# Four more row tiles by SyncE's per-row fetches in a two-layer graph network

**Profiler page.** How to read it: one execution, slowest core, us unless ns; L and a number is a source line. 1 busy time by engine, 2 the same in 40 slices (tenths; PEclk the granted TensorE clock), 3 DMA queues, 4 the chain that set the end, 5 groups by cost and what they waited for, 6 DMA issues and landing times. The chain is left out here.

```text
span 4221.7 us, 41999 instructions
## 1 busy us (share of the span) xinstructions
PE 2259.9 (54%) x6940; PEld 1190.5 (28%) x6940; DVE 2710.8 (64%) x4198; ACT 1723.8 (41%) x1957; POOL 3159.9 (75%) x3324
## 2 busy tenths in 40 slices
PE   3777777777767776766623333333333333333345
PEld 1344444343433443433611111111111111111123
DVE  5555455545554544445547777877787777877896
ACT  2222222222222222222225555655565555655572
POOL 7777777777777777777777777777777777777775
PEclk8665676666666666555556665666666666666566
DMA  5445455544454454454134444444544444444452
GB/s 173 159 150 181 155 173 165 173 165 149 159 178 149 151 176 159 149 167 142 50 93 160 148 162 170 161 159 150 169 170 160 145 165 169 160 157 153 162 179 85
DMA packets 194922, 654.37 MB, mean 155 GB/s; under 512 B 72994, under 2 KB 78169, under 8 KB 180188
## 3 DMA queue, kind: packets, MB, share of 16 engines
q10 hardware_dynamic: 69641, 476.37, 30.2%
q0 software_dynamic: 106080, 162.38, 15.6%
q1 hardware_dynamic: 18931, 12.95, 1.0%
HBM read 379.26 MB, written 272.16 MB: 154 GB/s over the span
## 5 line engine op out<-in xcount | busy, mean ns | idle before, releaser
L970 POOL DMA_INDIRECT fetched<-tab,sources x1575 | 1490.0, 946 | 480.6 <-issue 480.6
L412 POOL DMA_INDIRECT h_src<-h_tab,sources x1566 | 1490.7, 952 | 477.9 <-issue 470.0
L1270 PE MATMUL zb_ps<-fetched,ident 128*128 128x496 f32 (+7 forms) x440 | 408.0, 1018 | 1026.3 <-DMA fetched<-tab,sources 1026.3
L446 PE MATMUL hw<-w_twice,soft 128*128 128x128 f32 x1612 | 522.6, 423 | 525.4 <-DVE msg L644 521.8
L619 DVE TENSOR_SCALAR zc<-z,b1h 128x512 f32<-128x512 f32 x248 | 161.4, 651 | 851.4 <-PE z L431 845.2
L446 PEld LDWEIGHTS hw<-w_twice,soft 128*128 128x128 f32 x1612 | 379.2, 291 | 896.7 <-issue 863.8
L516 ACT ACTIVATE lg<-zc 128x512 f32<-128x512 f32 x248 | 136.7, 551 | 1170.2 <-DVE zc L619 1029.2
L1135 DVE TENSOR_TENSOR_SCAN units<-mask,zb_ps 128x512 f32<-128x512 f32 (+7 forms) x220 | 255.6, 1162 | 403.2 <-PE zb_ps L1270 387.6
L448 PE MATMUL hw<-w_twice,edge 128*128 128x128 f32 x1612 | 467.3, 389 | 0.0
L1012 ACT ACTIVATE wt<-wt 128x496 f32<-128x496 f32 (+7 forms) x220 | 131.4, 597 | 767.2 <-DVE wt L1138 762.4
L1263 PE MATMUL zb_ps<-units,ident 128*128 128x496 f32 (+7 forms) x440 | 312.3, 803 | 243.1 <-DVE pw_ps L1139 237.3
(11 more groups left out here) (231 smaller groups left out, 3388.3 us busy)
## 6 DMA issues: line engine op xcount, KB each, us to landing
rbf<-in_rbf_t ACTq DMA_DIRECT2D x61, 1664.0 KB
s<-rows ACTq DMA_DIRECT2D x48, 1984.0 KB, 7.0
h_src<-h_tab SPq DMA_DIRECT2D x3840, 0.2 KB
fetched<-tab SPq DMA_DIRECT2D x3712, 0.5 KB
edge<-in_ef_t ACTq DMA_DIRECT2D x61, 832.0 KB, 7.9
s<-rows ACTq DMA_DIRECT2D x61, 832.0 KB, 4.5
v<-zeros ACTq DMA_DIRECT2D x61, 832.0 KB, 9.7
vin<-v ACTq DMA_DIRECT2D x48, 992.0 KB
```

The source lines that it names most:

```text
L412: nc.gpsimd.indirect_dma_start(g[k % 2][:, t, :], None, d.h1_tab, bass.IndirectOffsetOnAxis(m.sources[:, edge_at:edge_at + 1], 0)).then_in ...
L446: nc.tensor.matmul(out[:, at:at + P], soft[k % 2][:, col:col + P], m.w2_twice[:, :], start=(r == 0), stop=False, skip_group_check=True)
L970: nc.gpsimd.indirect_dma_start(g[k % G2][:, t, :], None, d.tab2, bass.IndirectOffsetOnAxis(m.sources[:, edge_at:edge_at + 1], 0)).then_inc ...
L1270: nc.tensor.matmul(out[:, :, 1:], m.ident[:, :], g[k % G2][:, 0:SIZES2[k], c].rearrange("p t c -> p c t"), start=False, stop=True, skip_gr ...
```

**Starting point.**

- time, median of 3 runs: 4213.47 us (4213.18 to 4214.17)
- the profiled execution: 4223.74 us, span 4221.7 us
- granted clock of TensorE, mean: 0.625
- busy: PE / DVE / ACT / POOL: 2259.9 / 2710.8 / 1723.8 / 3159.9 us
- busy share of the span: 54% / 64% / 41% / 75%
- DMA, mean: 155 GB/s

**Computes.**

```python
def _L0_gnn_ref(new_node, rbf, edge_f, src, dst, W1, b1, W2, b2, W3, b3):
    h = softplus_b05(rbf @ W1 + b1) @ W2 + b2
    edge_f_new = edge_f @ W3 + b3
    m = new_node[src] * h + edge_f_new
    return jax.ops.segment_sum(m, dst, num_segments=N)

def _L1_gnn_ref(features, W_lin, b_lin, W_out, b_out, src, dst):
    ef = jnp.concatenate([features[src], features[dst]], axis=-1)
    att = jax.nn.relu(ef @ W_lin.T + b_lin)
    mx = jax.ops.segment_max(att, dst, num_segments=n_nodes)
    ex = jnp.exp(att - mx[dst])
    den = jax.ops.segment_sum(ex, dst, num_segments=n_nodes)
    alpha = ex / den[dst]
    new_features = jax.ops.segment_sum(alpha * ef, dst, num_segments=n_nodes)
    return new_features @ W_out.T + b_out

h = jnp.maximum(_layernorm(x, axis=-1), 0.0)
x = x + _L0_gnn_ref(h, edge_attr_128, edge_attr_64, src, dst, ...)
h = jnp.maximum(_layernorm(x, axis=-1), 0.0)
x = x + _L1_gnn_ref(h, ..., src, dst)
```

**Change tried.** The last tile of softmax chunks 49 and 52 (23 and 14 tiles) joins the tiles that SyncE fetches by row, so that POOL leaves it out. The last tile of each of the two sets of last rows (node 48 of each partition) is fetched by SyncE too: of `s1` in the node phase and of `s2` at the end. Their byte offsets are worked out on VectorE (`last_at_i`), written to DRAM and read back as two rows (`last_at`). The sections at the end are 7 instead of 8, the last one of 5 tiles instead of 4 and 1, and the arrivals of both sets share the semaphores `agg_in`.

```diff
...
 SETUP_SECTIONS = [(0, 20), (20, 40), (40, NB)]
-END_SECTIONS = [(0, 8), (8, 16), (16, 24), (24, 32), (32, 40), (40, 44), (44, 48), (48, NB)]
+END_SECTIONS = [(0, 8), (8, 16), (16, 24), (24, 32), (32, 40), (40, 44), (44, NB)]
 QUADS = [(b, min(b + 4, NB)) for b in range(0, NB, 4)]
...
 FETCHED1 = [k for k in range(CHUNKS) if k % 2 and SIZES[k] == K]
-FETCHED2 = [k for k in range(CHUNKS2) if k % 5 in (1, 2, 4) and SIZES2[k] == K2]
+FETCHED2 = [k for k in range(CHUNKS2) if k % 5 in (1, 2, 4) and SIZES2[k] == K2] + [CHUNKS2 - 6, CHUNKS2 - 3]
+LAST = NB - 1
 BLOCKS = 4
...
     return [b0 <= b < b1 for b0, b1 in sections].index(True)
+def agg1_arrivals(n):
+    return min(SECTIONS[n][1], LAST) - SECTIONS[n][0] if n < len(SECTIONS) else 0
 class Chain:
...
                 fetch_rows(nc, sp, m.row_at1, i, d.h1_tab, g[k % 2][:, SIZES[k] - 1, :], s.fetched1_in[k % 2])
+            sp.wait_ge(s.last_at_ready, 2)
+            for r in range(2):
+                sp.dma_start(d.last_tab[r, :, :], m.last_at_i[:, r:r + 1]).then_inc(s.last_at_in, 16)
+            sp.wait_ge(s.last_at_in, 32)
+            sp.dma_start(m.last_at[:, :], d.last_tab.rearrange("r p o -> r (p o)")).then_inc(s.last_at_in, 16)
+            sp.wait_ge(s.last_at_in, 48)
             sp.wait_ge(s.rows1_stored, 16 * CHUNKS)
...
                 ch.then_wait(nc.vector.tensor_copy(m.last_i[:, :], m.tmp[:, :]))
+                for r, size in enumerate((4 * C, 8 * C)):
+                    nc.vector.tensor_scalar(m.last_at_i[:, r:r + 1], m.tmp[:, LAST:NB], float(size), None, ALU.mult).then_inc(s.last_at_ready, 1)
+                dve.wait_ge(s.last_at_ready, 2)
                 ch.then_wait(nc.vector.scalar_tensor_tensor(m.tmp[:, :], m.start[:, :], float(-SKIP), m.has[:, :], ALU.add, ALU.mult))
...
             for n, (b0, b1) in enumerate(SECTIONS[1:], 1):
-                for b in range(b0, b1):
+                for b in range(b0, min(b1, LAST)):
                     nc.gpsimd.indirect_dma_start(agg[:, b - EARLY, :], None, d.s1,
...
             sp.dma_start(wo2[:, :], d.wout_t[C:2 * C, :]).then_inc(s.wab_in, 16)
+            fetch_rows(nc, sp, m.last_at, 0, d.s1, agg[:, LAST - EARLY, :], s.last_in)
             for n, (b0, b1) in enumerate(SECTIONS):
...
                 part = slice(b0, b1)
-                dve.wait_ge(s.agg_in[n], 16 * (b1 - b0))
+                dve.wait_ge(s.agg_in[n], 16 * (min(b1, LAST) - b0))
+                if b1 > LAST:
+                    dve.wait_ge(s.last_in, 16 * P)
                 own = agg[:, b0 - EARLY:b1 - EARLY, :] if n else m.agg_early[:, :, :]
...
                     sp.wait_ge(s.q_ready, BLOCKS * (k - G2 + 1))
-                fetch_rows(nc, sp, m.row_at2, i, d.tab2, g[k % G2][:, K2 - 1, :], s.fetched2_in[k % G2])
+                fetch_rows(nc, sp, m.row_at2, i, d.tab2, g[k % G2][:, SIZES2[k] - 1, :], s.fetched2_in[k % G2])
             sp.wait_ge(s.max_stored, 16 * CHUNKS2)
             sp.wait_ge(s.rows2_stored, 16 * CHUNKS2)
+            fetch_rows(nc, sp, m.last_at, 1, d.s2, agg[:, LAST, :], s.last_in)
             out = d.out.rearrange("(p b) c -> p b c", b=NB)
...
             for n, (b0, b1) in enumerate(END_SECTIONS):
-                for b in range(b0, b1):
+                for b in range(b0, min(b1, LAST)):
                     nc.gpsimd.indirect_dma_start(agg[:, b, :], None, d.s2,
-                                                 bass.IndirectOffsetOnAxis(m.last_i[:, b:b + 1], 0)).then_inc(s.agg2_in[n], 16)
+                                                 bass.IndirectOffsetOnAxis(m.last_i[:, b:b + 1], 0)).then_inc(s.agg_in[n], 16)
         @block.scalar
...
                 own = agg[:, b0:b1, :]
-                dve.wait_ge(s.agg2_in[n], 16 * (b1 - b0))
+                if b0 < LAST:
+                    dve.wait_ge(s.agg_in[n], 16 * (agg1_arrivals(n) + min(b1, LAST) - b0))
+                if b1 > LAST:
+                    dve.wait_ge(s.last_in, 2 * 16 * P)
                 ch.then_wait(nc.vector.reciprocal(own[:, :, 0:C], own[:, :, 0:C]))
...
         self.row_at_ready = sem("row_at_ready")
+        self.last_at_ready = sem("last_at_ready")
+        self.last_at_in = sem("last_at_in")
+        self.last_in = sem("last_in")
         self.fetched1_in = [sem(f"fetched1_in{q}") for q in range(2)]
...
         self.found_ready = [sem(f"found_ready{q}") for q in range(2)]
-        self.agg2_in = [sem(f"agg2_in{n}") for n in range(len(END_SECTIONS))]
         self.x_in = [sem(f"x_in{n}") for n in range(len(SETUP_SECTIONS))]
-        self.agg_in = [sem(f"agg_in{n}") for n in range(len(SECTIONS))]
+        self.agg_in = [sem(f"agg_in{n}") for n in range(max(len(SECTIONS), len(END_SECTIONS)))]
 class Dram:
...
         self.h1_tab = nc.dram_tensor("h1_tab", [NODES_PAD, C], fp32).ap()
+        self.last_tab = nc.dram_tensor("last_tab", [2, P, 1], i32).ap()
         self.cnt_tab = nc.dram_tensor("cnt_tab", [NODES_PAD + 1, 1], fp32).ap()
...
         self.last_i = sb("last_i", [P, NB], i32)
+        self.last_at_i = sb("last_at_i", [P, 2], i32)
+        self.last_at = sb("last_at", [2, P], i32)
         self.start_i = sb("start_i", [P, NB], i32)
...
```

**Estimate beforehand.** The prediction had POOL, VectorE and SyncE take turns setting the end, with SyncE's row fetch deciding: 17 lost at chunk 52, minus 1.25, 1.25 and 1.2 gained, put as 4213.5 + 13.5 = 4227 us, 8 in 10 between 4217 and 4236.

**Effect.** The edit hardly moved the run time (+0.31%).

The kernel takes 4226.73 us (8 runs, 4225.33 to 4227.45) against 4213.88 us before (8 runs, 4213.18 to 4214.26): 12.85 us slower, ratio 1.0031 with a 95% interval of 1.0022 to 1.0039. The forecast was 4227 us.

A forecast was written before the change was run, and what follows sets the result against it.

The forecast's parts named there:

- The gate: Short softmax chunks: chunk 52's tile may not begin before chunk 49's last products, which end at 4054.33.
- The rate: SyncE's row fetch for chunk 52: 0.459 us a row, 60 us for the rows, about 2 us to land and first matmul.
- its 13.3 us: Whole kernel: net slowdown, 17 - 1.25 - 1.25 - 1.2 = 13.3 us, then added as 4213.5 + 13.5 = 4227 us.
- the term of 17 us: Before chunk 52: tile there near 4115 with the gather saved, VectorE's start today 4098.63; about 17 us lost.
- The tile of chunk 49: Short chunks: begins at 3966, lands near 4027 before VectorE's start at 4033.16, costs nothing, saves one gather of 1.25 us.
- The tile of the node phase: Node phase: one gather off POOL gains 1.25 us; the new fetch is wanted only for the last section.
- The end: End gathers: one fewer on POOL gains 1.25 us, one last section less about 1.2 us; fetch in just before POOL's last.

**Why the prediction was right, and which of its terms were not.**

**The main cause, in one line.** The kernel is 12.85 us slower because SyncE needs 56.3 us to fetch chunk 52's tile row by row and may not begin before chunk 49, the last user of the same buffer, is done with it; that leaves 44.3 us until VectorE wants the chunk, and VectorE idles 14.61 us before it. Shown from three sides: the kernel before with this tile alone took 14.79 us longer than before; the change without this tile took 3.10 us less than before; and the change with all four tiles, but with this one in a slot that is free earlier, took 3.22 us less than before. (Each is set against the kernel before in its own series.)

**The gate.** The forecast reasoned that the fetch of a tile may start only when the buffer's last user is done, and that for chunk 52 this is at the end of chunk 49's products. Right: the first index load came at 4043.4, with those products. With the tile in a slot that is free earlier the fetch began at 4023.8, while chunk 49's first scan came at 4030.25; the work was the same and the loss was gone.

**The rate.** The forecast took 60 us for 128 rows from a stretch in full chunks (0.459 us a row) and 2 us to land, 61.7 us from the products to the scan. Measured 58.6 us: the issues took 56.3 us. Rows do not go at one pace: in the trace after, 32 rows with their index load (2.1 to 2.2 us) took 12.5 to 13.0 us where the mean share of the DMA engines was 0.18 to 0.33, and 15.2 to 17.8 us where it was 0.51 to 0.63; chunk 49's tile took 60.8 us in all, and at the end, at a share of 0.19, 128 rows took 48.2 us plus one load. So 3.1 us of the forecast wait were too much. Another 0.6 us are in its sum, which says 17 us where its own times give 4115 - 4098.63 = 16.4 us (and its 13.3 us became 13.5 in the last step). With the tile saved before it, the term of 17 us measured 13.2 us (107.39 - 94.22, from chunk 48's first scan to chunk 52's).

**The tile of chunk 49.** Forecast: lands before it is wanted, saves 1.25 us. It did land in time: its issues end at 4015.7 and the chunk starts at 4022.23. That VectorE's wait before the chunk fell from 2.55 to 1.38 us shows little by itself, for this wait was 1.3 to 2.4 us in the six traces with the tile and 2.0 and 2.6 in the two without. The stretch says more, and bears the forecast out on average: from chunk 48's first scan to chunk 52's it was 94.22 us before, and 92.54 to 93.42 in the five kernels that have this tile and do not wait for chunk 52's, 0.8 to 1.7 us less and 1.3 on average.

**The tile of the node phase.** Forecast 1.25 us. Right: from the first gather of last rows to the gather of `open_row` it is 129.87 us instead of 131.14, and 129.84 to 129.89 in all six kernels that have it, 131.03 in the one other that does not.

**A gain that nobody forecast.** From chunk 52's first scan to the own-row gather it took 45.81 us instead of 46.65, where the forecast put nothing. It does not come from the lost time: in the kernel before with chunk 52's tile alone it was 46.70 us, and without chunk 52's and the end's fetches 45.63. All of it lies between the issue of the last store of `s` and the own-row gather that waits for it (4.2 or 4.3 us in the two traces without the tiles of chunk 49 and the node phase, 3.3 us in the six with them). Why that store lands sooner stays open. Without chunk 52's and the end's fetches the kernel was 3.41 us faster than before, this gain included.

**The end: the step that failed.** The forecast took it that POOL's row of gathers sets the end, so that one gather less gives 1.25 us, and added 1.2 us for one section less, 2.45 us in all; the stretch from the own-row gather (POOL's last ahead of the end gathers) to the end got 0.71 us longer (76.42 to 77.13). Three things were behind it. First, POOL sets the pace only up to section 4 (tiles 32 to 39; section 5 is 40 to 43, section 6 begins at 44): VectorE waited for gathers before each division of sections 0 to 4, and for none behind. In the kernel before, VectorE reached section 6's division at 4211.18, straight behind section 4's results (4210.84 to 4211.26), with no wait:

```profile
4145.28 0.94 POOL L976 DMA_INDIRECT own_row<-s,first_i  x1 [2.89 <-DMA s<-rows]
...
4198.85 3.35 DVE L1230 RECIPROCAL fetched<-fetched 128x512 f32<-128x512 f32 x1 [4.82 <-DMA fetched<-s,last_i]
...
4211.18 1.74 DVE L1230 RECIPROCAL fetched<-fetched 128x256 f32<-128x256 f32 x1
4214.83 0.54 DVE L1230 RECIPROCAL fetched<-fetched 128x64 f32<-128x64 f32 x1
```

The gather taken off POOL, of tile 48, had started at 4208.02, gathers took 2.5 us to land, and it was not wanted before 4214.83. So nothing waited for it. After, POOL's last gather started 61.1 us behind the own-row gather instead of 62.7, and VectorE came to section 6's division at 67.3 us instead of 65.9. Second, SyncE issues nothing else while it fetches rows: the first output store left at 4173.66 before and at 4197.93 after, behind the fetch, and three stores at once pushed section 4's gathers back: its division began 53.57 us behind the own-row gather before and 54.68 after. With two stores put between the groups of rows and the third right behind them it was 53.73 us, against 54.80 in the same kernel with all stores behind the rows. Third, the joined section did bring something, 10.21 instead of 10.86 us from section 4's last result to the end of the span, which paid for about half of the delay; but with chunk 52's tile back on POOL the whole stretch was 77.9 us with seven sections and with eight, so the gain is shown for the tail of this trace and no further. From section 4's division to its last result it took 0.25 us more (12.24 against 11.99), which was not followed up. With the end fetch and seven sections put in or left out together the difference was 0.3 us (3.10 against 3.41 us below before).

**Luck in the sum.** The mechanism of the loss was right, but the nearness of 4227 to 4226.73 us is luck: errors in opposite directions met. The wait was put 3.8 us too high (17 against 13.2), the end 3.2 us too low (-2.45 against +0.71), and the 0.8 us behind chunk 52's start were missing. The stretches add up to 13.2 - 1.3 - 0.8 + 0.7 = 11.8 us; the other 1.1 us up to 12.85 lie between stretches of single traces and medians of runs, and the interval (9.3 to 16.4 us) covers them.

**What to carry to other kernels.**

A transfer that is slow but free (on an idle engine) is judged by its own length against the time between the release of its buffer and its use: in full chunks it fits (60.8 us for chunk 49's tile, 62.3 for chunk 47's in the kernel before, where 86.3 us lay between the end of chunk 44's products and chunk 47's first scan), while the 56.3 us of chunk 52's tile did not fit into 44.3. Before putting such work into the short chunks at the end of a loop, look for a slot that is released earlier: here ten slots of offset turned 12.85 us of loss into 3.2 us of gain (ratio 0.9992, 0.9983 to 1.0001). And an engine that is "idle" may be holding duties between its waits: ask what else it issues in that time, here the output stores.

**What the runs showed of the hardware.**

The Trainium skill, page "DMA: Bandwidth & Descriptors", section "Issuing engine by pattern", assigns plain loads to SyncE and indirect transfers to GpSimd, and calls the first path generally faster. For gathered rows the traces bear out the assignment, and the faster path is the other one by far: a tile of 128 rows, one DMA each, takes SyncE 50 to 62 us to issue, and POOL with one indirect DMA 1.25 us, with 2.5 us to land.

SyncE's rows go more slowly while the DMA engines are busy: 32 rows of 512 B with their index load took 12.5 to 13.0 us at a mean share of 0.18 to 0.33, and 15.2 to 17.8 us at 0.51 to 0.63 (the tiles of chunks 49 and 52 in the trace after). Other activity varies with the share, so the share is not shown to be the cause.

Three stores of 256 KB set off within 1.4 us delayed gathers issued by another engine by 1.1 us (section 4's division 54.80 against 53.73 us behind the own-row gather). A single such store in the same place, at 4194.06 in the kernel before, went with 53.57 us. The same page, section "Issuing engines are not separate DMA queues", says that DMAs of all engines run on the same 16 DMA engines and interleave; the trace agrees so far as the delay goes, and no run here shows on which of them it arose.
